# Feed-forward's first row blocks prepared and projected beside the last steps of attention

**Profiler page.** How to read it: one execution, slowest core, us unless ns; L and a number is a source line. 1 busy time by engine, 2 the same in 40 slices (tenths; PEclk the granted TensorE clock), 3 DMA queues, 4 the chain that set the end, 5 groups by cost and what they waited for, 6 DMA issues and landing times.

```text
span 1265.2 us, 28891 instructions
## 1 busy us (share of the span) xinstructions
PE 1157.3 (91%) x10276; PEld 830.8 (66%) x10276; DVE 987.4 (78%) x2065; ACT 953.2 (75%) x2418; POOL 743.4 (59%) x518
## 2 busy tenths in 40 slices
PE   5588789999999899998999999999999759999998
PEld 3256567777777677776777777777776525555554
DVE  6877658888888888888778898888886358888885
ACT  2438777778878888888888787778877438888886
POOL 2487556778676776767677787768773022222221
PEclk9789889999999999999999999999999679999999
DMA  6133421111122212221121111111110011212110
GB/s 222 37 100 114 133 93 41 33 33 26 49 56 56 56 47 69 56 60 48 47 61 39 34 25 42 46 32 25 30 23 19 2 55 51 67 52 66 50 59 34
DMA packets 81437, 69.12 MB, mean 55 GB/s; under 512 B 48280, under 2 KB 62616, under 8 KB 81304
## 3 DMA queue, kind: packets, MB, share of 16 engines
q1 hardware_dynamic: 71608, 49.02, 14.1%
q10 hardware_dynamic: 9696, 18.36, 5.0%
HBM read 51.09 MB, written 16.25 MB: 53 GB/s over the span
## 4 chain that ended last, share of the span: by engine, by line
PE 58%; ACT 21%; issue 7%; DVE 7%; POOL 4%; ACTq 1%; DMA 1%; DVEq 0%; SPq 0%; POOLq 0%
PE PJ L640 25%; PE PT L777 8%; ACT Pb L1143 7%; PE Z L958 5%; PE Z L767 4%; ACT PTs L1157 4%; PE CTX L792 4%; PE PJ L982 3%; POOL kr L502 2%; PE CTX L810 2%; PE PJ L724 1%; ACTq L1035 1%; ACT KF L1125 1%; PE PT L971 1%; ACT W L1053 1%
## 5 line engine op out<-in xcount | busy, mean ns | idle before, releaser
L502 POOL TENSOR_TENSOR kr<-kvar,half 128x16 f32<-128x16 f32 (+1 forms) x96 | 317.3, 3305 | 76.5 <-DVE kvar L1488 69.0
L1143 ACT ACTIVATE Pb<-Z,nmax 100x345 f32<-100x345 f32 x512 | 277.7, 556 | 17.3 <-DVE SD L1516 14.1
L1521 DVE TENSOR_REDUCE nmax<-Z 100x2 f32<-100x690 f32 x256 | 220.6, 868 | 44.2 <-PE Z L767 44.2
L1157 ACT ACTIVATE PTs<-PT 128x400 f32<-128x400 f32 (+1 forms) x384 | 192.7, 502 | 65.1 <-PE PT L777 61.7
L777 PE MATMUL PT<-ident,Pb 100*128 100x100 f32 (+1 forms) x1536 | 208.7, 259 | 31.9 <-ACT PTs L1157 30.1
L777 PEld LDWEIGHTS PT<-ident,Pb 100*128 100x128 f32 (+1 forms) x1536 | 165.7, 149 | 88.2 <-issue 53.0
L958 PE MATMUL Z<-W,XQT 128*128 128x512 fp8e4 (+1 forms) x600 | 128.7, 365 | 2.0 <-issue 1.2
L1143 ACT ACTIVATION_READ_ACCUMULATOR Pb<-Z,nmax 100x1 f32 x512 | 109.4, 214 | 0.0
L502 POOL TENSOR_TENSOR qr<-qvar,half 125x16 f32<-125x16 f32 x26 | 77.0, 2963 | 41.5 <-DVE qvar L1470 41.4
L958 PEld LDWEIGHTS Z<-W,XQT 128*128 128x128 bf16 x600 | 58.8, 98 | 60.9 <-issue 5.3
L499 POOL TENSOR_TENSOR KT1low<-KF,KT1high 128x512 fp32r<-128x512 f32 (+1 forms) x48 | 58.3, 1215 | 64.3 <-DVE KT1high L1503 64.3
(11 more groups left out here) (218 smaller groups left out, 3044.2 us busy)
## 6 DMA issues: line engine op xcount, KB each, us to landing
Yf<-yT SPq DMA_DIRECT2D x32, 361.0 KB, 3.5
XC<-x_scratch SPq DMA_DIRECT2D x25, 256.0 KB, 2.7
out<-OUT SPq DMA_DIRECT2D x25, 256.0 KB, 2.0
Xb<-x SPq DMA_DIRECT2D x25, 250.0 KB
x_scratch<-X SPq DMA_DIRECT2D x25, 250.0 KB
VB<-vd_scratch SPq DMA_DIRECT2D x256, 4.0 KB, 1.9
RW<-w1r ACTq DMA_DIRECT2D x4, 704.0 KB, 4.7
RW<-w2r ACTq DMA_DIRECT2D x4, 704.0 KB, 4.1
```

The costliest lines, as they stand in the source:

```text
L502: pool.tensor_tensor(dst, src, half[0:rows, 0:n], ALU.pow).then_inc(ready, 1)
L1143: act.activation(Pb[0:S1, g % 2, j, :], S[j][0:S1, 0:MAIN], ACT.Exp, bias=nmax[:, h:h + 1], accum_out=rsum[b[1] % 2][:, h:h + 1]).then_inc ...
L1157: act.activation(PTs[CH * (g % 2) + c][0:ROWS[c], :], PT[0:ROWS[c], 0:GROUP * S1], ACT.Copy).then_inc(pt_copied, 1)
L1521: dve.tensor_reduce(nmax[:, h:h + 2], Z[0:S1, 2 * i:2 * i + 2, 0:MAIN], X, ALU.max, negate=True).then_inc(s_max, 1)
```

**Old kernel.**

| what | number |
|---|---|
| time, median of 3 | 1264.77 us |
| the profiled execution's own time | 1267.11 us |
| its span in the trace | 1265.2 us |
| TensorE busy | 1157.3 us (91%) |
| VectorE busy | 987.4 us (78%) |
| ScalarE busy | 953.2 us (75%) |
| GpSimd busy | 743.4 us (59%) |

**Computes.**

```python
def _bitlinear(x, w):
    xn = _rmsnorm(x)
    xq = _ste(xn, _act_quant(xn))          # rows to 8-bit integers, by the row's maximum
    wq = _ste(w, _weight_quant(w))         # weights to -1, 0, 1
    return jnp.einsum('bsd,hd->bsh', xq, wq)

# attention: x (32, 100, 512), y (32, 361, 256), 16 heads of 32; y_dca is the last 16 rows of y
q = _ln((x @ Wq + bq).reshape(b, s1, H, HD), qn_w, qn_b)
k = _ln(kv[..., :HD], kn_w, kn_b)          # kv = y_main @ [Wk, Wv] + [bk, bv]
ctx = _attn(q, k, v) + _attn(q, k_dca, v_dca)
x1 = x + ctx @ Wo + bo                     # of _layernorm(x)
# feed-forward of _layernorm(x1): w1, w2 (1408, 512), w3 (512, 1408)
out = x1 + _bitlinear(silu(_bitlinear(xl, w1)) * _bitlinear(xl, w2), w3)
```

**Patch.** The feed-forward buffers that share memory with attention now lie over what the projections of queries, keys and values use (Wq, Wk, Wv, Y, XNT, Qb, QF, Kb, KF and their like); Wo, Bo and the x tiles are moved behind those. The transfer queue loads the first 6 blocks after the last value projection and the last key and query parts, ahead of the last steps' stores. Block 0 is normed, quantised, turned and given its first W1/W2 part within the last live step of each engine's program; block 1 is normed there too. On TensorE, block 0's other parts and block 1's turn stand ahead of the last two output tiles; on VectorE block 0's whole pass stands ahead of the last two additions to x1. Blocks 0 and 1 are turned into other PSUM banks than the rest.

```diff
 CHUNK = 352
...
         Wq = pair("Wq", [P, QC, QD], early)
-        Wo = pair("Wo", [P, QC, QD], early)
         Wk = pair("Wk", [P, KC, QD], early)
         Wv = pair("Wv", [P, KC, QD], early)
-        Bq, Bk, Bo = (sb(n, [P, QD], F32, early) for n in ("Bq", "Bk", "Bo"))
-        Xb = [sb(f"Xb{i}", [QR, QD], F32, early) for i in range(4)]
+        Bq, Bk = (sb(n, [P, QD], F32, early) for n in ("Bq", "Bk"))
         Yf = sb("Yf", [P, KC * S2], F32, early)
         Y = [pair(f"Y{i}", [P, KC * S2], early) for i in range(2)]
+        XNT = pair("XNT", [P, QC * QR], early)
+        Qb = sb("Qb", [QR, QD], F32, early)
+        QF = sb("QF", [P, QD], F32, early)
+        Kb = [sb(f"Kb{i}", [P, QD], F32, early) for i in range(CH)]
+        Ksq = sb("Ksq", [P, QD], F32, early)
+        KF = [sb(f"KF{i}", [P, NG, P], F32, early) for i in range(2)]
+
+        Wo = pair("Wo", [P, QC, QD], early)
+        Bo = sb("Bo", [P, QD], F32, early)
+        Xb = [sb(f"Xb{i}", [QR, QD], F32, early) for i in range(4)]
         xstat = sb("xstat", [QR, 6], F32, early)
         xmv = sb("xmv", [QR, 2], F32, early)
...
-        XNT = pair("XNT", [P, QC * QR], early)
-        Qb = sb("Qb", [QR, QD], F32, early)
-        QF = sb("QF", [P, QD], F32, early)
...
-        Kb = [sb(f"Kb{i}", [P, QD], F32, early) for i in range(CH)]
-        Ksq = sb("Ksq", [P, QD], F32, early)
-        KF = [sb(f"KF{i}", [P, NG, P], F32, early) for i in range(2)]
...
         def steps(eng, body):
 
-            for k in range(BATCH + 3):
+            for k in range(BATCH + 1):
                 body((0, k))
 
+        def last_steps(body):
+
+            for k in range(BATCH + 1, BATCH + 3):
+                body((0, k))
+
         def tsteps(eng, body):
 
-            body((0, 0), True, True, False)
             for k in range(1, 5):
...
-            steps(sp, body)
-
-
-            for p in range(2):
-                sp.wait_ge(x1_stored[p], 16 * TILES // 2)
...
-            for k in range(4):
+            for k in range(BATCH - 1):
+                body((0, k))
+
+            sp.wait_ge(v_done, CH * BATCH)
+            sp.wait_ge(kt_low, CH * BATCH)
+            sp.wait_ge(qt_low, TILES)
+            for p in range(2):
+                sp.wait_ge(x1_stored[p], 16 * 4)
+            for k in range(AHEAD):
                 load_t((0, k))
+            for k in range(BATCH - 1, BATCH + 3):
+                body((0, k))
+            for p in range(2):
+                sp.wait_ge(x1_stored[p], 16 * TILES // 2)
 
             def tbody(t, loads, prepares, projects):
                 if projects:
                     store_t(shift(t, -1))
-                if loads:
+                if loads and not (isinstance(t[0], int) and t[1] + 4 < AHEAD):
                     load_t(shift(t, 4))
...
+            steps(pool, body)
             t_rsqrt((0, 0))
             roots((0, 0))
             back((0, 0))
             t_rsqrt((0, 1))
             roots((0, 1))
-
-            def tbody(t, loads, prepares, projects):
-                back(shift(t, 1))
-                if prepares:
-                    t_rsqrt(shift(t, 2))
-                roots(shift(t, 2))
-
+            last_steps(body)
+            tbody((0, 0), True, True, False)
             tsteps(pool, tbody)
...
                 if live(prev):
                     freed((live(next1), kt_full, CH * num(next1) + 2), (output(prev2), x1_ready, tile_num(out_tile(prev2)) + 1), (live(next1), k_biased, CH * num(next1) + 3), (live(b), v_copied, CH * num(b) + 2), (live(prev2), ctx_normed, num(prev2) + 1))
                     turn_d(prev, A)
+                    if at(b, 32):
+                        turn_t((0, 0))
...
                     context(prev, 3)
+                    if at(b, 32):
+                        pe.wait_ge(f_quant, CHUNKS)
+                        ups((0, 0), 0)
...
-            steps(pe, body)
...
+            def turned_bank(t):
+
+                return (S[2], PT)[t[1]] if isinstance(t[0], int) and t[1] < 2 else PJ[0]
+
 
             def turn_t(t):
                 pe.wait_ge(t_quant, tnum(t) + 1)
-                if isinstance(t[0], int) and t[1] == 0:
-                    pe.wait_ge(x1_ready, TILES)
+                if at(t, 0):
+                    pe.wait_ge(p_exp, H * BATCH)
+                    pe.wait_ge(s_dca, NG * BATCH)
                 else:
                     pe.wait_ge(t_ready, tnum(t))
+                if at(t, 1):
+                    pe.wait_ge(pt_copied, CH * NG * BATCH)
+                if at(t, 2):
+                    pe.wait_ge(x1_ready, TILES)
+                    pe.wait_ge(ctx_copied, BATCH)
                 for c in range(QC):
-                    mm = pe.transpose(XTB[:, c * P:c * P + P], TZ[:, c * P:c * P + P], ident[:, :])
+                    mm = pe.transpose(turned_bank(t)[:, c * P:c * P + P], TZ[:, c * P:c * P + P], ident[:, :])
                 mm.then_inc(t_turned, 1)
 
...
-            pe.wait_ge(ctx_copied, BATCH)
-            pe.wait_ge(f_quant, CHUNKS)
-            turn_t((0, 0))
...
+            steps(pe, body)
+            ups((0, 0), 1)
+            turn_t((0, 1))
+            ups((0, 0), 2)
+            last_steps(body)
             tsteps(pe, tbody)
...
                 if live(prev2):
                     softmax(prev2, 15)
+                    if at(b, 33):
+                        square_t((0, 0))
...
                     copy_pt(prev2, 3, 2)
                     copy_d(prev2, B)
+                    if at(b, 33):
+                        copy_t((0, 0))
...
-            steps(act, body)
...
-
-            square_t((0, 0))
-            copy_t((0, 0))
-            square_t((0, 1))
...
+            steps(act, body)
+            last_steps(body)
+            square_t((0, 1))
+            tbody((0, 0), True, True, False)
             tsteps(act, tbody)
...
                 A, B = (PJ[b[1] % 2], PJ[1 - b[1] % 2])
                 if live(prev):
                     dca_shift(prev)
+                    if at(b, 32):
+                        means((0, 0))
...
                     dca_scale(prev)
+                    if at(b, 32):
+                        dve.wait_ge(t_largest, 1)
+                        factors((0, 0))
+                        t_quantise((0, 0))
...
                     spread_r(prev)
+                    if at(b, 32):
+                        t_stats((0, 1))
+                        dve.wait_ge(t_bn, 2)
+                        t_moments((0, 1))
+                        t_norm((0, 1))
+                        t_max((0, 1))
+                        means((0, 1))
...
                     high_ctx(prev)
+                    if at(b, 31):
+                        t_stats((0, 0))
+                        dve.wait_ge(t_bn, 1)
+                        t_moments((0, 0))
...
                     row_max(b, 3, 1)
+                    if at(b, 31):
+                        t_norm((0, 0))
+                        t_max((0, 0))
...
-            steps(dve, body)
...
-
-            dve.wait_ge(ctx_copied, BATCH)
-            for k in range(2):
-                t_stats((0, k))
-                dve.wait_ge(t_bn, k + 1)
-                t_moments((0, k))
-                t_norm((0, k))
-                t_max((0, k))
-                means((0, k))
-                if k == 0:
-                    dve.wait_ge(t_largest, 1)
-                    factors((0, 0))
-                    t_quantise((0, 0))
...
+            steps(dve, body)
+            tbody((0, 0), True, True, False)
+            last_steps(body)
             tsteps(dve, tbody)
```

More of the change, by code:

```diff
@@ L54 @@
 NT = TOKENS // P
+AHEAD = 6
 HC = HID // P
@@ L590, in _ @@
                 pool.memset(KT[1][part][:, :, S2:SW].bitcast(F32), 0.0).then_inc(const_ready, 1)
-            steps(pool, body)
             def t_rsqrt(t):
@@ L613, in back, with tbody @@
                                    factor(e, WEIGHED_RMS, 2), ALU.mult).then_inc(back_done, 1)
+            def tbody(t, loads, prepares, projects):
+                back(shift(t, 1))
+                if prepares:
+                    t_rsqrt(shift(t, 2))
+                roots(shift(t, 2))
+            steps(pool, body)
             t_rsqrt((0, 0))
@@ L928, in _ @@
             pe.wait_ge(dkt_high, DT)
-            steps(pe, body)
-            GB, UB, TB, YB, XTB = [S[0], S[2]], [S[1], S[3]], [PT, CTX], PJ[1], PJ[0]
+            GB, UB, TB, YB = [S[0], S[2]], [S[1], S[3]], [PT, CTX], PJ[1]
+            def turned_bank(t):
+                return (S[2], PT)[t[1]] if isinstance(t[0], int) and t[1] < 2 else PJ[0]
             def turn_t(t):
                 pe.wait_ge(t_quant, tnum(t) + 1)
-                if isinstance(t[0], int) and t[1] == 0:
-                    pe.wait_ge(x1_ready, TILES)
+                if at(t, 0):
+                    pe.wait_ge(p_exp, H * BATCH)
+                    pe.wait_ge(s_dca, NG * BATCH)
                 else:
                     pe.wait_ge(t_ready, tnum(t))
+                if at(t, 1):
[3 more added lines that the diff above has]
```

(10 more changed lines are left out.)

**Estimate beforehand.** The prediction took one dependent chain to bound the seam between attention and feed-forward: 28.35 - 11.7 (TensorE's work) - 2.5 (new waits) = about 14 us saved, so 1250.5 us, between 1245 and 1258.

**Effect.** Run time went down by 1.3%.

The changed kernel takes 1249.14 us (median of 4 runs, 1248.05 to 1252.67) against 1265.92 us for the kernel before beside it; the ratio is 0.9868, 95% interval 0.9835 to 0.9900: 16.8 us or 1.3% faster. Single runs of one kernel lie up to 8 us apart here, so the experiments are read by their ratios and, for shares of a few microseconds, by the traces. The profiled span fell from 1265.2 to 1246.2 us, 19.0 us; the execution profiled before took 1267.11 us and the one after 1248.05 us.

The account below looks back on a forecast made before the run.

Parts of the forecast that it names:

- A chain bounds the seam, not an engine's load: Between attention and feed-forward: output products, store 1.93 us, load 2.81 us, norm, quantising and block 0's first 16 products, 5.33 us.
- TensorE's own work of 11.7 us stays: Between 1008.22 and 1036.57: 24 output products about 5.4 us, block 0's 24 products 5.1 us, two turns 1.2 us.
- 2.5 us of new waits: Last attention step: estimate for ScalarE's squares and copies, VectorE's wait for block 1's squares, and a held-back last context product.
- 28.35 us to be filled, counted from the first output product: TensorE's seam before the change, from the output products at 1008.22 to block 1's first products at 1036.57.
- What that start gains should reach the end: From block 1's first products on, TensorE is nearly full, so their earlier start should shorten the whole time.
- the place of block 0's products ahead of the output products: On TensorE at the seam: block 0 no longer awaits the output products; no separate size given.
- The feared way to a slower time: Waits at every engine, half clock through the seam: 11.7 us become some 23, 8 us of waits, 1268 us; slower 0.04.

**Why the prediction was right.**

The forecast was 1250.5 us, about 14 us saved; the kernel takes 1249.14 us, 16.8 us less (ratio 0.9868, 0.9835 to 0.9900).

The main cause: at the seam between attention and feed-forward TensorE waited 15.8 us, 11.0 of them for block 0's quantised rows, and now waits 1.4 us. The stretch from the turn (transposition on TensorE) of the last batch's second softmax to block 1's first W1/W2 products shrank from 33.7 to 16.5 us: 14.4 us by these waits and about 3 us because the same products and turns ran at a higher clock (15.7 us before, 12.4 us after). With the whole preparation of block 0 (load, norm, quantising, turn) run beside the last attention step and every W1/W2 product left behind the output products, the kernel already took 0.9917 (0.9883 to 0.9951) of the time before, 10.5 us less. With the layout and the early loads alone it took 0.9978 (0.9961 to 0.9995), 2.8 us less: the round trip through HBM is the smaller part of the preparation. The traces agree: store and load took 4.7 us before, and the way from block 0's statistics to its first products 7.2 us (1021.09 to 1028.27).

- "A chain bounds the seam, not an engine's load": right. Products added to the gap of 11.0 us held TensorE at full clock there without shortening the chain, and shortened that stretch by only 1.2 us; the change shortened it by 17.2 us.
- "TensorE's own work of 11.7 us stays": right. The 24 output products took 5.54 us (forecast 5.4), block 0's 24 products 5.4 us (5.1) and two turns 1.5 us (1.2), 12.4 us in all; the first turn ran at half clock, 0.85 us instead of 0.44.
- "2.5 us of new waits", an estimate for what the work inserted into the last attention step holds up: mis-sized. TensorE waited 1.2 us for block 1's quantised rows and 0.2 us for VectorE's pass over block 0's first hidden part (the product behind silu). Block 1's squares do stand behind the copy of the last context in ScalarE's order and hold VectorE, but TensorE had block 0's second part to multiply for most of that time.
- "28.35 us to be filled, counted from the first output product": the window was too short. TensorE stood idle 2.4 us just ahead of it in the kernel before, waiting for the last context's norm, and block 0's first products now fill that wait as well. This and the smaller waits, less the 0.7 us by which the work was larger, make the about 3 us by which the stretch lost 17.2 rather than 14 us.
- "What that start gains should reach the end": right, and 1.3 us came on top. Before, the turns behind block 1's first W1/W2 products waited 0.54 and 0.32 us for factors that VectorE finished 3.6 us after those products began, and block 1 to block 2 took 10.07 us; now the output products give VectorE and ScalarE time ahead of block 1, the factors are finished 1.4 us after its first products begin, the two waits are gone, and it takes 8.78 us. With block 0's products put back behind the output products, and VectorE's pass over block 0 behind the last additions, it is 10.07 us again.
- That the place of block 0's products ahead of the output products is worth something, the forecast had only in the order it counted. Run in one set, the whole change took 1252.69 us and the other order, with TensorE kept busy in its wait for the norm, 1256.42 us. How much of the difference is the place stays open: the added products ran past the wait by 1.8 us, and that is in it.

The feared way to a slower time, the inserted waits with half clock through the whole seam, showed only in part: a second trace of the changed kernel had block 0's first eight products at 3.45 us instead of 2.10 us, and its stretch was 17.83 us instead of 16.48 us.

**What to carry to other kernels.**

Where two stages of a kernel meet, add up the waits of the engine that is full on both sides: here 15.8 us in a stretch of 33.7 us, although the page showed TensorE at 91% busy. Then ask which of the second stage's inputs are finished long before the first stage ends; memory that only held dead operands of the first stage can take them, and the idle engines can prepare them. Here it also paid to put the first products of the new stage into the old stage's last wait, and to keep the old stage's independent tail for the time in which the new stage's first results go through the other engines.

**What the runs showed of the hardware.**

The clock of TensorE in the last attention step was not the same in two traces of one kernel. Between 1005 and 1010 us the whole change was granted 0.93 in one trace and 0.50 in the other, that is mostly the upper of its two levels (1.2 and 2.4 GHz) or the lower one throughout:

```profile
1005.00:1010.00 5.00, 5.00 (x40) 2.83 (x30) 0.55 (x2) 1.68 (x4) 0.32 (x1) 0.93 0.00 0
```

```profile
1005.00:1010.00 5.00, 5.00 (x38) 2.81 (x38) 0.00 (x0) 1.32 (x3) 0.00 (x0) 0.50 0.01 3
```

In the 5 us ahead of these both were granted 0.50 and TensorE was busy for 4.41 us. The second trace runs 2.25 us later here (`turn_d` at 1005.07 and 1002.82), so the two windows do not hold quite the same work; but the same eight products, block 0's first, took 2.10 us in the one and 3.45 us in the other. Output products (f32) with 512 columns started 0.42 us apart at the lower level and 0.23 us apart at the upper one (1009.02 to 1009.44 and 1014.52 to 1014.75 with block 0's products put back). The Trainium skill, page "TensorE: Matmul & The Clock Gate", section "Wait — 56ns, not 53.3ns?", gives 426.7 and 215.7 ns for 512 columns; the trace agrees with the first and shows 0.23 us for the second. Block 1's first 16 products, fp8 with 512 columns, took 3.47 us at the upper level after the change, 0.217 us each, which agrees with the second.

Products that only fill a wait have a length that depends on the clock they start at: 16 of them, started at the lower level, took 5.02 us and overran a wait of 3.65 us, while 46 of them started at the upper level took 10.59 us, or 3.7 us for 16.
